# A vision block of patch embedding, selective scan and quantised feed-forward on eight cores: fewer filler matmuls ahead of the first embedding, its two loads cut 4:2 instead of 3:3, the position table moved to the front of each embedding sum

## The chip, the cores and the metric

The kernel runs on all 8 NeuronCores of one Trainium2 chip. Every core works on 16 of the 128 images and exchanges nothing with the others. The time is the device time of the slowest core in microseconds (us). Three timed runs of the kernel before gave 106.62, 106.82 and 106.73 us, median 106.73 us.

Engines are named as in the profile: PE is TensorE (matmul), PEld its weight loads, DVE is VectorE, ACT is ScalarE, POOL is GpSimd, SP is SyncE, which here only issues DMAs and waits for them.

## What is computed

```python
h = conv(x, w, stride 16) + conv_b, as 16 tokens per image of width 192   # patch embedding
h = h + pos_table[pos_ids]                       # one row of the table for each of the 16 tokens
h = concat([cls_tok, h])                         # 17 tokens per image
h = h + mamba(layernorm(h))                      # 192 -> 384, convolution of 4 taps, scan over 17 tokens, 16 states
h = h + bitlinear_ffn(layernorm(h))              # weights of three levels, 512 wide
```

Only the first two lines are touched by the change. A patch has 3 x 16 x 16 = 768 numbers, so the embedding of one token is a sum over six slices of 128 numbers (`KP` = 6). To these the kernel adds a seventh product: a one-hot matrix of 17 rows (16 token places and a row of ones) times a matrix `kind` of 17 rows, which holds the 16 rows of the position table and the convolution's bias.

## The kernel before

The 16 images of a core are worked on in two groups of 8 (`GROUPS`; 128 tokens without the class token, 136 with it). Everything up to the step sizes of the scan is done by group; the scan itself and the feed-forward part are done in three tiles of 6, 5 and 5 images.

Each engine follows a list written out by hand. `PE_BEFORE`, `DVE_BEFORE`, `ACT_BEFORE` and `POOL_BEFORE` say what an engine does ahead of each of the scan's 30 or so units. An entry of `PE_BEFORE` is (step, i, j, bank of PSUM). The engines meet by semaphores. SP issues all the loads in the order of `SP_ORDER`: `in0`, `in1`, `x1`, `wi`, then the four taps of the convolution and the rest. The loads share one queue.

The start of the program on PE, which the change touches, is this:

- `warm` (line 1020 in the profile): matmuls of a tile of ones by itself, whose result nobody reads. The lists have 13 and then 18 of them, 31 in all; a matmul of 32-bit numbers is shown in the trace as two instructions, so there are 62. A `warm` entry with the number 0 issues nothing.
- `emb` (lines 1037 and 1040): the embedding of a group. Group 0 is in two parts. Part 0 waits for `in0` and takes slices 0 to 2; part 1 waits for `in1` and takes slices 3 to 5, and then the product with the one-hot matrix (line 1040), which ends the sum. Group 1 waits for `x1` (the patches of images 8 to 15) and takes all six slices and the one-hot product.
- `in0` and `in1` are two halves of one array: three slices of the patches of group 0 and of the embedding's weights each; behind `in1` stand the small vectors `vec` too. `in0` lies in the last two of nine ring buffers of the scan (`rings`), which the scan fills much later; `in1` lies in `head1`.
- `turnx` (lines 1050, 1052) turns the normalised tokens, `xin` (line 1062) is the first projection, `conv` (line 1087) the convolution with 72 instructions in group 0, `dt` (line 1099) the projection to step sizes, for which PE waits for the convolution's activation (ACT) and the load `dtx` (`wdx`).
- `zero` with a number of matmuls of 0 issues nothing.

Between the embedding and `xin` the tokens are normalised: DVE takes the statistics (line 777), POOL the root (line 497), ACT copies the embedding out of PSUM (line 591), DVE normalises (line 785), PE turns, ACT copies the turned tokens (line 603).

Of the kernel before, what the change touches and what calls it, by code (L numbers as in the profile page):

```python
# [26 lines left out]
CORES, P, BANK = 8, 128, 512  # L27
# [4 lines left out]
HID, HC = 192, 96  # L32
KP = 3 * PATCH * PATCH // P
# [15 lines left out]
NX = GROUPS[0][1] * (T - 1)  # L49
# [19 lines left out]
UNIT = {u: k for k, u in enumerate(UNITS)}  # L69
FIRST = [UNIT[t, 0, 0] for t in range(NT)]  # L70
LAST = [UNIT[t, len(SG[t]) - 1, IC - 1] for t in range(NT)]
RING = 9
PARTS = (((0,), (1,), (2,)), ((0, 1, 2),))

# [5 lines left out]
VECS = 91  # L80
# [36 lines left out]
def left_after_pairs(k):  # L117

    t, i, _ = UNITS[k]
    ns = SG[t][i][1]  # L120
    return ns - ns // 2 if (t, i) in PAIRED else ns
# [6 lines left out]

SP_ORDER = ['in0', 'in1', 'x1', 'wi', 'tap2', 'tap1', 'tap0', 'tap3', 'raw1', 'dtx', 'raw2', 'wo', 'rows']
PE_BEFORE = {  # L130
    0: [("warm", 13, 0, 7), ("warm", 18, 0, 1), ("warm", 0, 0, 7), ("emb", 0, 0, 0), ("emb", 0, 1, 0),
        ("emb", 1, 0, 5), ("turnx", 0, 0, 4), ("turnx", 1, 0, 0), ("xin", 0, 0, 3), ("turnx", 2, 0, 6),
        ("conv", 0, 0, 3), ("conv", 0, 1, 3), ("warm", 0, 0, 7), ("conv", 0, 2, 3), ("conv", 0, 3, 0),
        ("conv", 0, 4, 0), ("conv", 0, 5, 0), ("conv", 0, 6, 3), ("w", 0, 0, 2)],
    1: [("conv", 0, 7, 0), ("conv", 0, 8, 5), ("conv", 0, 9, 5), ("conv", 0, 10, 5), ("conv", 0, 11, 5),
        ("warm", 0, 0, 1), ("dt", 0, 0, 3), ("bc", 0, 0, 1), ("xin", 1, 0, 5), ("dt", 0, 1, 3), ("warm", 0, 0, 7),
        ("dt", 0, 2, 6), ("w", 1, 0, 2)],
    2: [("dterm", 0, 0, 7), ("zero", 0, 0, 7), ("selB", 0, 0, 4), ("selC", 0, 0, 0), ("conv", 1, 0, 1),
        ("zero", 0, 0, 7), ("conv", 1, 1, 1), ("conv", 1, 2, 1), ("conv", 1, 3, 1), ("w", 2, 0, 6)],
    3: [("conv", 1, 4, 1), ("conv", 1, 5, 1), ("w", 3, 0, 5)],  # L140
    4: [("zero", 0, 0, 7), ("conv", 1, 6, 1), ("w", 4, 0, 5)],
# [84 lines left out]
def weighed(k, by_dve):  # L226

    return sum((j in DVE_WEIGHED) == by_dve for j in range(k + 1))
# [71 lines left out]
def vit_block(nc, first0, first1, x1, kinds, w_in, conv_w, w_dtx, w_out, f_in, f_out, rows, out):  # L300
    ctx = ExitStack()
    with ctx:
        def sb(name, shape, dt=F32):
            return ctx.enter_context(nc.sbuf_tensor(name, shape, dt))

        def sem(name):
            return ctx.enter_context(nc.semaphore(name))

        xp1 = sb("xp1", [P, KP, NX])
        rings = sb("rings", [P, RING * BANK])  # L310
        ring = [rings[:, r * BANK:(r + 1) * BANK] for r in range(RING)]
        half = KP // 2
        half_cols = half * (NX + HID)
        head0 = rings[:, (RING - 2) * BANK:(RING - 2) * BANK + half_cols]
        head1 = sb("head1", [P, half_cols + VECS])
        head, vec = (head0, head1), head1[:, half_cols:]
        kind_hot = sb("kind_hot", [KINDS, HID + NX + HID])
        kind, hot, cls = kind_hot[:, 0:HID], kind_hot[:, HID:HID + NX], kind_hot[0:1, HID + NX:]
        wi = sb("wi", [HC, 2, 2 * INNER])
# [53 lines left out]
        def bank(b, n=BANK, rows_=P, off=0):  # L373
            return ps[0:rows_, b * BANK + off:b * BANK + off + n]
# [11 lines left out]
        ready_sem = [sem(f"bank{b}_ready") for b in range(8)]  # L386
# [11 lines left out]
        def take(eng, name, i, j=0):  # L398

            b, _, n, scanned = PLAN[name, i, j]  # L400
            if n:
                eng.wait_ge(free_sem[b], n)
            if scanned:
                eng.wait_ge(S["h_ready"], scanned)
            return b
# [4 lines left out]
        def flat(ap):  # L410
            return ap.rearrange("p a n -> p (a n)")
# [63 lines left out]
        def _(pool):  # L475
# [47 lines left out]
            def weigh_state(k):  # L523
# [6 lines left out]
                else:  # L530
                    pool.wait_ge(S[f"c{t}_loaded"], 16)
                h = ring[k % RING][:, 0:ns * M[t]]
                left = left_after_pairs(k)
# [210 lines left out]
        def _(dve):  # L744
# [95 lines left out]
            def scan(k):  # L840
# [21 lines left out]
                dve.wait_ge(S["decay_ready"], FIRST[TILES_OF[g][0]] + IC * i + c + 1)  # L862
                if k >= RING:
                    dve.wait_ge(S["summed"], SUM_OF[k - RING] + 1)
                dve.tensor_tensor_scan(ring[k % RING][:, 0:n], flat(dec[g][:, c, TILES_OF[g].index(t), s0:s0 + ns, :]),  # L865
# [32 lines left out]
            def scan_out(t):  # L898
                b = PLAN["y", t, 0][0]
                dve.wait_ge(S["summed"], SUM_OF[LAST[t]] + 1)  # L900
                for g in NEEDS[t]:
# [114 lines left out]
        def _(pe):  # L1016
# [7 lines left out]
            def emb(g, h, b):  # L1024

                if h == 0:
                    take(pe, "emb", g, 0)
                    pe.wait_ge(S["in0_loaded"], 16)
                if g == 1:
                    pe.wait_ge(S["x1_loaded"], 16)  # L1030
                to = bank(b, HID, NX)
                for k in range(half * h, half if g == 0 and h == 0 else KP):
                    if k == half:
                        pe.wait_ge(S["in1_loaded"], 16)
                    part, x_at, w_at = head[k // half], k % half * NX, half * NX + k % half * HID
                    x = xp1[:, k] if g == 1 else part[:, x_at:x_at + NX]
                    pe.matmul(to, x, part[:, w_at:w_at + HID], start=(k == 0), stop=False)  # L1037
                if g > 0 or h == 1:
                    pe.wait_ge(S["kinds_loaded"], 16)
                    pe.matmul(to, hot, kind, start=False, stop=True).then_inc(ready_sem[b], 1)  # L1040

            def turnx(e, _, b):
                take(pe, "turnx", e, 0)
# [107 lines left out]
            def state_sum(n, _, b):  # L1151
# [7 lines left out]
                if weighed(last_k, True):  # L1159
                    pe.wait_ge(S["hC_ready"], weighed(last_k, True))  # L1160
                end, left = k + nc_ - 1 == LAST[t], left_after_pairs(k)
                at = k % RING * BANK
# [78 lines left out]
            def ffn_second(t, _, b):  # L1241
# [3 lines left out]
                for c in range(FC):  # L1245
# [4 lines left out]
                last.then_inc(ready_sem[b], 1)  # L1250

            step = {"warm": warm, "emb": emb, "turnx": turnx, "xin": xin, "z": z, "conv": conv, "dt": dt, "bc": bc,
                    "wsum": wsum_total, "bT": b_turned, "turnu": u_turned, "w": inflow, "dterm": dterm, "zero": zeros, "sum": state_sum, "out": out_product,
                    "turn1": turn1, "turn2": turn2, "ffn2": ffn_second,
# [77 lines left out]
```

## Time and profile before

| | before |
|---|---|
| median of the timed runs | 106.73 us (106.62 to 106.82) |
| the profiled execution's own time | 106.86 us |
| span of its slowest core (core 7) | 105.1 us |
| spans of its eight cores | 103.9 to 105.1 us |
| PE busy | 97.2 us (92%) |
| DVE, ACT, POOL busy | 67.2, 64.4, 57.9 us |
| DMA | 10.23 MB, nearly all of it in the first 29 us |

The span is the time from a core's first instruction to its last; the execution's own time has some 1.8 us more around it. PE being busy means that an instruction is in it, a filler as much as any other.

### The profile page before, as it was taken

The page shows a single profiled execution, that of the slowest core. Times are in us where ns is not written, and L with a number is a line of the kernel's source. Part 1 is how long each engine was busy: PE and PEld are TensorE (multiplying, and loading weights), DVE is VectorE, ACT ScalarE, POOL GpSimd, SP SyncE. Part 2 cuts the span into 40 slices and gives each one's busy share as a digit, 9 for nine tenths or more (in the row PEclk, how much of TensorE's full clock was granted, in tenths as well). Part 3 has the DMA queues.
Part 4 walks back from the last instruction along what each step waited for, and adds up shares of the span by engine and source line. Part 5 has one row for each costly group of instructions (what it writes and reads, how often), then busy time and mean ns, then how long its engine had stood idle before and what let it go on. Part 6 is the DMA issues. An engine that isn't in the chain of part 4 may idle for free.

```text
span 105.1 us, 1993 instructions; the slowest of 8 cores (103.9 to 105.1 us)
## 1 busy us (share of the span) xinstructions
PE 97.2 (92%) x638; PEld 82.9 (79%) x638; DVE 67.2 (64%) x162; ACT 64.4 (61%) x168; POOL 57.9 (55%) x77
## 2 busy tenths in 40 slices
PE   5999987999799999999997999999999997787974
PEld 5999866999799999999763567856867697576863
DVE  1020331000048999999899987999989997883970
ACT  4001113404699999999999999997575212556540
POOL 6204421000000099999966999979999994226600
PEclk9999998599999999999999999999999999999999
DMA  1989999998500540000598200000000000000011
GB/s 10 289 218 264 299 339 316 344 315 303 201 19 9 112 163 0 0 6 4 97 182 192 111 0 6 0 0 0 0 0 0 0 3 0 0 0 9 0 30 50
DMA packets 3276, 10.23 MB, mean 97 GB/s; under 512 B 417, under 2 KB 1233, under 8 KB 3138
## 3 DMA queue, kind: packets, MB, share of 16 engines
q1 hardware_dynamic: 3248, 10.07, 33.5%
q8 instruction: 5, 0.08, 0.3%
q10 hardware_dynamic: 18, 0.03, 0.2%
q14 instruction: 5, 0.04, 0.1%
HBM read 9.68 MB, written 0.44 MB: 96 GB/s over the span
## 4 chain that ended last, share of the span: by engine, by line
PE 80%; DVE 11%; ACT 4%; issue 2%; POOL 1%; DVEq 0%; ACTq 0%
PE ps L1087 17%; PE ps L1165 14%; PE ps L1197 13%; PE ps L1020 10%; PE ps L1062 6%; PE ps L1099 4%; PE ps L1037 4%; PE ps L1211 2%; PE ps L1144 2%; DVE sm L987 2%; DVE rings L865 2%; PE ps L1110 1%; PE ps L1228 1%; PE ps L1040 1%; PE ps L1131 1%
## 5 line engine op out<-in xcount | busy, mean ns | idle before, releaser
L534 POOL TENSOR_TENSOR rings<-rings,Cs 128x408 f32<-128x408 f32 (+2 forms) x30 | 32.0, 1076 | 23.4 <-DVE rings L865 23.2
L865 DVE TENSOR_TENSOR_SCAN rings<-dec,ps 128x408 f32<-128x408 f32 (+2 forms) x30 | 30.7, 1050 | 1.2 <-PE ps L1165 0.4
L659 ACT ACTIVATE dec<-dlt,A 128x96 f32<-128x96 f32 (+1 forms) x96 | 28.9, 392 | 0.2 <-ACT cw L638 0.2
L1165 PE MATMUL ps<-rings,ident 128*128 128x255 f32 (+3 forms) x88 | 19.2, 368 | 0.0
L1165 PEld LDWEIGHTS ps<-rings,ident 128*128 128x128 f32 x88 | 15.5, 189 | 4.1 <-issue 1.6
L1087 PE MATMUL ps<-xinT,cw 128*128 128x128 f32 (+2 forms) x144 | 18.2, 289 | 0.2 <-ACT xinT L607 0.2
L1087 PEld LDWEIGHTS ps<-xinT,cw 128*128 128x128 f32 x144 | 17.7, 204 | 0.6 <-ACT xinT L607 0.6
L1197 PE MATMUL ps<-cw 85*128 85x425 f32 (+1 forms) x36 | 15.7, 548 | 1.0 <-DVE rings L865 1.0
L1020 PE MATMUL ps<-ones 128*128 128x128 f32 x118 | 15.4, 293 | 1.1 <-DVE ones L746 1.1
L1020 PEld LDWEIGHTS ps<-ones 128*128 128x128 f32 x118 | 15.1, 208 | 1.3 <-DVE ones L746 1.1
L791 DVE TENSOR_SCALAR xinT<-ps,head 128x136 f32<-128x136 f32 x6 | 1.9, 350 | 13.3 <-PE ps L1099 13.2
L1197 PEld LDWEIGHTS ps<-cw 85*128 85x128 f32 x36 | 6.5, 190 | 4.6 <-issue 4.2
L577 ACT ACT_TABLE_LOAD x6 | 7.7, 1283 | 1.4 <-PEq L1326 1.3
L540 POOL TENSOR_TENSOR rings<-rings 128x204 f32<-128x204 f32 (+1 forms) x12 | 7.9, 662 | 0.9
L855 DVE TENSOR_TENSOR ps<-ps,u 128x408 f32<-128x408 f32 x12 | 6.9, 579 | 0.5
L493 POOL TENSOR_TENSOR sm<-sm,mhalf 85x1 f32<-85x1 f32 (+1 forms) x9 | 5.0, 559 | 4.0 <-DVE sm L769 3.7
L1062 PE MATMUL ps<-xnT,wi 96*128 96x136 f32 x48 | 6.2, 282 | 0.8 <-ACT xnT L603 0.8
L1062 PEld LDWEIGHTS ps<-xnT,wi 96*128 96x128 f32 x48 | 5.8, 190 | 1.0 <-issue 1.0
L619 ACT ACTIVATE xc<-ps,head 128x136 f32<-128x136 f32 x6 | 2.0, 372 | 6.4 <-PE ps L1087 6.4
L1099 PE MATMUL ps<-xc,wdx 128*128 128x136 f32 x36 | 4.9, 286 | 0.6 <-ACT xc L619 0.6
L1099 PEld LDWEIGHTS ps<-xc,wdx 128*128 128x128 f32 x36 | 4.4, 190 | 0.9 <-issue 0.9
L520 POOL TENSOR_SCALAR diag_d<-ident,head 128x128 f32<-128x128 f32 x3 | 1.8, 605 | 5.8 <-DMA head<-first 5.8
(123 smaller groups left out, 118.9 us busy)
## 6 DMA issues: line engine op xcount, KB each, us to landing
cw<-conv_w SPq DMA_DIRECT2D x4, 576.0 KB, 13.4
Cs<-c_rows SPq DMA_DIRECT2D x2, 680.0 KB, 8.1
raw<-f_in SPq DMA_DIRECT2D x1, 1024.0 KB, 17.4
wdx<-w_dtx SPq DMA_DIRECT2D x1, 720.0 KB, 19.0
Cs<-c_rows SPq DMA_DIRECT2D x1, 612.0 KB, 4.8
wi<-w_in SPq DMA_DIRECT2D x1, 576.0 KB, 11.2
row<-rows SPq DMA_DIRECT2D x1, 544.0 KB, 20.1
head<-first SPq DMA_DIRECT2D x1, 525.5 KB, 7.8
```

What stands on the lines that cost most here:

```text
L534: product = pool.tensor_tensor(h, h, flat(Cs[t][:, s0:s0 + ns, :]), ALU.mult)
L540: pool.tensor_tensor(a, a, h[:, left * M[t]:], ALU.add).then_inc(S["pC_ready"], 1)
L577: act.preload_act_table_set(table)
L659: last = act.activation(to, src, ACT.Exp, scale=A[:, c, s:s + 1])
L855: dve.tensor_tensor(chunks(w, ns), chunks(bank(b, n), ns), u[:, c:c + 1, TCOL[t]].to_broadcast([P, ns, M[t]]), ALU.mult).then_inc(S["w_rea ...
L865: dve.tensor_tensor_scan(ring[k % RING][:, 0:n], flat(dec[g][:, c, TILES_OF[g].index(t), s0:s0 + ns, :]), w, 0.0, ALU.mult, ALU.add).then_ ...
L1020: pe.matmul(bank(b, P), ones[:], ones[:], start=True, stop=True)
L1062: last = pe.matmul(bank(b, N[g], P, m * N[g]), wi[:, c, first_col + m * P:first_col + (m + 1) * P], xnT[:, c, COLS[g]], start=(c == 0), st ...
L1087: last = pe.matmul(to, cw[:, tap, c, m * P:(m + 1) * P], src, start=(starts and c == 0), stop=(ends and c == IC - 1))
L1099: last = pe.matmul(bank(b, N[g], P, j * N[g]), wdx[:, c, m * P:(m + 1) * P], xc[:, c, COLS[g]], start=(c == 0), stop=(c == IC - 1))
L1165: last = pe.matmul(bank(b, nc_ * M[t], P, cs[0] * M[t]), ident[:], h[:, :, r * M[t]:(r + 1) * M[t]], start=False, stop=(end and r == left ...
L1197: pe.matmul(bank(b, ns * M[t]), uT[t][0:M[t], c * P:(c + 1) * P], wide_b[t][0:M[t], s0:s0 + ns, :], start=True, stop=True).then_inc(ready_ ...
```

## The change

Five things are edited.

1. The list of PE begins with 9 fillers instead of 31. 5 more stand between the two parts of the embedding of group 0.
2. The cut between `in0` and `in1` moves: `HEADS` = (0, 4, 6), so `in0` has four of the six slices and `in1` two and the vectors. The bytes are the same in sum. `in0` now lies in three ring buffers (6 to 8 of 0 to 8).
3. The one-hot product is the first of each embedding sum and not the last; the last slice's product now ends the sum and sets the semaphore.
4. An entry `zero` of unit 2, with no matmuls in it, moves by three places.
5. On the host the two arrays are cut at the new place.

```diff
+HEADS = (0, 4, KP)
...
-    0: [("warm", 13, 0, 7), ("warm", 18, 0, 1), ("warm", 0, 0, 7), ("emb", 0, 0, 0), ("emb", 0, 1, 0),
...
+    0: [("warm", 9, 0, 7), ("emb", 0, 0, 0), ("warm", 5, 0, 7), ("emb", 0, 1, 0), ("emb", 1, 0, 5),
...
-        half = KP // 2
-        half_cols = half * (NX + HID)
-        head0 = rings[:, (RING - 2) * BANK:(RING - 2) * BANK + half_cols]
-        head1 = sb("head1", [P, half_cols + VECS])
...
+        cols = [(HEADS[h + 1] - HEADS[h]) * (NX + HID) for h in range(2)]
+        spared = RING - math.ceil(cols[0] / BANK)
+        head0 = rings[:, spared * BANK:spared * BANK + cols[0]]
+        head1 = sb("head1", [P, cols[1] + VECS])
...
-                for k in range(half * h, half if g == 0 and h == 0 else KP):
-                    if k == half:
+                if h == 0:
+                    pe.wait_ge(S["kinds_loaded"], 16)
+                    pe.matmul(to, hot, kind, start=True, stop=False)
+                for k in range(HEADS[h], HEADS[1] if g == 0 and h == 0 else KP):
+                    if k == HEADS[1]:
                         pe.wait_ge(S["in1_loaded"], 16)
...
-                    pe.matmul(to, x, part[:, w_at:w_at + HID], start=(k == 0), stop=False)
+                    last = pe.matmul(to, x, w, start=False, stop=(k == KP - 1))
                 if g > 0 or h == 1:
-                    pe.wait_ge(S["kinds_loaded"], 16)
-                    pe.matmul(to, hot, kind, start=False, stop=True).then_inc(ready_sem[b], 1)
+                    last.then_inc(ready_sem[b], 1)
```

This is the start of PE's program before (`ones` is the fillers' operand, `rings` holds `in0`, `head` holds `in1`, `xp` is `x1`, `kind_hot` the one-hot product; the number at the end counts the matmuls):

```order
L1020 MATMUL ps<-ones 128x128 x31
L1037 MATMUL ps<-rings 128x192 x3
L1037 MATMUL ps<-head 128x192 x3
L1040 MATMUL ps<-kind_hot 128x192
L1037 MATMUL ps<-rings,xp 128x192 x3
L1037 MATMUL ps<-head,xp 128x192 x3
L1040 MATMUL ps<-kind_hot 128x192
L1050 MATMUL ps<-ones,xn 96x16 x2
L1052 MATMUL ps<-ident,xn 96x128 x2
```

And the same place with the change:

```order
L1021 MATMUL ps<-ones 128x128 x9
L1035 MATMUL ps<-kind_hot 128x192
L1043 MATMUL ps<-rings 128x192 x4
L1021 MATMUL ps<-ones 128x128 x5
L1043 MATMUL ps<-head 128x192 x2
L1035 MATMUL ps<-kind_hot 128x192
L1043 MATMUL ps<-rings,xp 128x192 x4
L1043 MATMUL ps<-head,xp 128x192 x2
L1055 MATMUL ps<-ones,xn 96x16 x2
L1057 MATMUL ps<-ident,xn 96x128 x2
```

17 fillers are gone, and of the 14 that are left 5 stand behind the first five products of the embedding. From `turnx` on, and on every other engine, the instructions and their order are the same as before, with line numbers 1 to 5 higher.

SP's first loads before (partitions x numbers of 4 bytes):

```order
L449 DMA rings<-first 128x960
L449 DMA head<-first 128x1051
L449 DMA xp<-x 128x768
L449 DMA wi<-w_in 96x1536
L449 DMA cw<-conv_w 128x1152 x4
```

And with the change:

```order
L450 DMA rings<-first 128x1280
L450 DMA head<-first 128x731
L450 DMA xp<-x 128x768
L450 DMA wi<-w_in 96x1536
L450 DMA cw<-conv_w 128x1152 x4
```

The order of the loads stands; 320 numbers per partition (160 KB) go from the second into the first.

## Rows read from the trace of the kernel before

**Rows 1.** Spans and granted TensorE clock of three cores (fastest, late one, slowest).

```profile
core 1: 104.6 us, clock 1.000
core 2: 103.9 us, clock 1.000
...
core 7: 105.1 us, clock 0.984
```

**Rows 2.** The chain that ended last, core 7: start us, us, what.

```profile
1.11 8.60 PE ps L1020 x62
9.71 1.95 PE ps L1037 x12
11.66 0.52 PE ps L1040 x2
12.18 2.15 PE ps L1037 x12
14.32 0.52 PE ps L1040 x2
...
16.25 1.64 PE ps L1062 x12
...
18.52 9.64 PE ps L1087 x72
...
28.70 0.93 PE ps L1099 x6
```

**Rows 3.** The same chain of core 1.

```profile
1.11 9.77 PE ps L1020 x62
...
13.35 2.15 PE ps L1037 x12
...
19.70 8.36 PE ps L1087 x72
28.60 0.93 PE ps L1099 x6
```

**Rows 4.** The same chain of core 2.

```profile
18.80 8.36 PE ps L1087 x72
27.70 0.93 PE ps L1099 x6
```

**Rows 5.** Timeline, core 7: start us, us, engine; in brackets idle time and releaser.

```profile
0.80 0.42 SPq L449 DMA_DIRECT2D rings<-first  x1
...
1.72 0.42 SPq L449 DMA_DIRECT2D xp<-x  x1
...
2.93 3.33 SPq L449 DMA_DIRECT2D cw<-conv_w  x4
...
5.74 0.35 DVE L774 BATCH_NORM_STATS2 stx<-kind_hot 1x6 f32<-1x192 f32 x1 [4.36 <-DMA kind_hot<-kinds]
...
6.97 0.56 SPq L449 DMA_DIRECT2D wdx<-w_dtx  x1
...
9.11 0.24 ACT L585 ACTIVATE A<-head 128x48 f32<-128x48 f32 x1 [6.52 <-DMA head<-first]
```

**Rows 6.** DMA issues, core 7: KB each, median us from issue to landing.

```profile
cw<-conv_w SPq DMA_DIRECT2D x4, 576.0 KB, 13.4
...
wdx<-w_dtx SPq DMA_DIRECT2D x1, 720.0 KB, 19.0
...
head<-first SPq DMA_DIRECT2D x1, 525.5 KB, 7.8
rings<-first SPq DMA_DIRECT2D x1, 480.0 KB, 5.1
xp<-x SPq DMA_DIRECT2D x1, 384.0 KB, 9.6
```

**Rows 7.** Stretches, core 7: length, busy us (instructions) of PE, PEld, DVE, ACT, POOL; PEclk.

```profile
1.00:4.00 3.00, 2.89 (x13) 2.90 (x14) 0.38 (x17) 1.28 (x1) 2.18 (x6) 1.00 0.54 134
4.50:9.00 4.50, 4.50 (x43) 4.50 (x42) 0.53 (x2) 0.00 (x0) 0.00 (x0) 1.00 0.96 247
...
18.00:21.00 3.00, 2.78 (x13) 2.51 (x12) 0.00 (x0) 1.71 (x2) 0.00 (x0) 0.50 0.99 344
```

**Rows 8.** The same of core 1.

```profile
1.00:6.50 5.50, 5.39 (x25) 5.39 (x26) 0.91 (x19) 1.28 (x1) 2.18 (x6) 1.00 0.80 209
```

More of the change, by code:

```diff
@@ L130 @@
 PE_BEFORE = {
-    0: [("warm", 13, 0, 7), ("warm", 18, 0, 1), ("warm", 0, 0, 7), ("emb", 0, 0, 0), ("emb", 0, 1, 0),
-        ("emb", 1, 0, 5), ("turnx", 0, 0, 4), ("turnx", 1, 0, 0), ("xin", 0, 0, 3), ("turnx", 2, 0, 6),
-        ("conv", 0, 0, 3), ("conv", 0, 1, 3), ("warm", 0, 0, 7), ("conv", 0, 2, 3), ("conv", 0, 3, 0),
-        ("conv", 0, 4, 0), ("conv", 0, 5, 0), ("conv", 0, 6, 3), ("w", 0, 0, 2)],
+    0: [("warm", 9, 0, 7), ("emb", 0, 0, 0), ("warm", 5, 0, 7), ("emb", 0, 1, 0), ("emb", 1, 0, 5),
+        ("turnx", 0, 0, 4), ("turnx", 1, 0, 0), ("xin", 0, 0, 3), ("turnx", 2, 0, 6), ("conv", 0, 0, 3),
+        ("conv", 0, 1, 3), ("warm", 0, 0, 7), ("conv", 0, 2, 3), ("conv", 0, 3, 0), ("conv", 0, 4, 0),
+        ("conv", 0, 5, 0), ("conv", 0, 6, 3), ("w", 0, 0, 2)],
     1: [("conv", 0, 7, 0), ("conv", 0, 8, 5), ("conv", 0, 9, 5), ("conv", 0, 10, 5), ("conv", 0, 11, 5),
@@ L137 @@
         ("dt", 0, 2, 6), ("w", 1, 0, 2)],
-    2: [("dterm", 0, 0, 7), ("zero", 0, 0, 7), ("selB", 0, 0, 4), ("selC", 0, 0, 0), ("conv", 1, 0, 1),
+    2: [("dterm", 0, 0, 7), ("selB", 0, 0, 4), ("selC", 0, 0, 0), ("conv", 1, 0, 1), ("zero", 0, 0, 7),
         ("zero", 0, 0, 7), ("conv", 1, 1, 1), ("conv", 1, 2, 1), ("conv", 1, 3, 1), ("w", 2, 0, 6)],
@@ L311, in vit_block @@
         ring = [rings[:, r * BANK:(r + 1) * BANK] for r in range(RING)]
-        half = KP // 2
-        half_cols = half * (NX + HID)
-        head0 = rings[:, (RING - 2) * BANK:(RING - 2) * BANK + half_cols]
-        head1 = sb("head1", [P, half_cols + VECS])
-        head, vec = (head0, head1), head1[:, half_cols:]
+        cols = [(HEADS[h + 1] - HEADS[h]) * (NX + HID) for h in range(2)]
+        spared = RING - math.ceil(cols[0] / BANK)
+        head0 = rings[:, spared * BANK:spared * BANK + cols[0]]
+        head1 = sb("head1", [P, cols[1] + VECS])
+        head, vec = (head0, head1), head1[:, cols[1]:]
         kind_hot = sb("kind_hot", [KINDS, HID + NX + HID])
@@ L1031, in emb @@
                 to = bank(b, HID, NX)
-                for k in range(half * h, half if g == 0 and h == 0 else KP):
-                    if k == half:
-                        pe.wait_ge(S["in1_loaded"], 16)
-                    part, x_at, w_at = head[k // half], k % half * NX, half * NX + k % half * HID
-                    x = xp1[:, k] if g == 1 else part[:, x_at:x_at + NX]
-                    pe.matmul(to, x, part[:, w_at:w_at + HID], start=(k == 0), stop=False)
+                if h == 0:
[3 more added lines that the diff above has]
+                    if k == HEADS[1]:
+                        pe.wait_ge(S["in1_loaded"], 16)
+                    p = k >= HEADS[1]
+                    j, n = k - HEADS[p], HEADS[p + 1] - HEADS[p]
+                    x = xp1[:, k] if g == 1 else head[p][:, j * NX:(j + 1) * NX]
+                    w = head[p][:, n * NX + j * HID:n * NX + (j + 1) * HID]
+                    last = pe.matmul(to, x, w, start=False, stop=(k == KP - 1))
                 if g > 0 or h == 1:
-                    pe.wait_ge(S["kinds_loaded"], 16)
-                    pe.matmul(to, hot, kind, start=False, stop=True).then_inc(ready_sem[b], 1)
+                    last.then_inc(ready_sem[b], 1)
             def turnx(e, _, b):
@@ L1304, in first @@
     def first(x0):
-        cut = [np.split(v, 2, axis=1) for v in (x0, tok_w)]
+        cut = [np.split(v, [v.shape[1] // KP * HEADS[1]], axis=1) for v in (x0, tok_w)]
         halves_ = [np.concatenate([v[h] for v in cut], axis=1) for h in range(2)]
```

## The prediction

> **What bounds the kernel now.** I read the spans of the cores first, then the chain of waits of three cores, then the loads, then short stretches of PE. The spans [rows 1] differ by 1.2 us: 103.9 us in core 2, 104.6 in core 1, 105.1 in core 7, though every core does the same work. The chains [rows 2 to 4] say where the difference arises. The step-size projection (L1099), the first work behind the convolution of group 0, starts at 27.70 us in core 2, 28.60 in core 1 and 28.70 in core 7. From there to the end it is 103.9 - 27.70 = 76.2, 104.6 - 28.60 = 76.0 and 105.1 - 28.70 = 76.4 us. So what comes behind takes the same time wherever it begins, and a core whose front is earlier by up to a microsecond ends earlier by as much. The front decides, and the slowest core's front is what is timed.
>
> The front of core 7 [rows 2] is an unbroken chain on PE: 62 filler instructions to 9.71 us, embedding 0 to 12.18, embedding 1 to 14.84, then the normalisation and the first projection to the convolution's start at 18.52. The reader is to see that the fillers start it, not a load. `in0` lands at 0.80 + 5.1 = 5.9 us, and `in1` is there by 9.1, where ACT is released by it [rows 5, 6]. PE could have begun 3.8 us earlier.
>
> The clock is the other half. The granted-clock column says 1.00 from the start, but the spacing of the fillers says otherwise: 13 instructions from 1.11 to 4 us are 0.22 us each, 43 in 4.5 us are about 0.11 each (the count takes in those cut by the edges) [rows 7]. That is the 1.2 and the 2.4 GHz level. In core 7 the rate doubled at about 4 us, after 2.9 us of unbroken fillers; core 1 has only 25 instructions by 6.5 us [rows 8], so it rose there after some 5.5 us. That is why its 62 fillers take 9.77 us and not 8.60 [rows 3]. Core 7 lost clock once more: 0.50 from 18 to 21 us [rows 7], behind the thin work between 14.84 and 18.52. Its 72 convolution instructions take 9.64 us where cores 1 and 2 take 8.36 [rows 2 to 4]: the fall costs 1.28 us.
>
> **What each part is worth, core 7.** Fillers: the first 9 are 18 instructions. 13 at half rate end at 4 us, 5 at 0.11 end at 4.6 us. In a core that is still at half rate they end at 1.11 + 18 x 0.22 = 5.1 us.
>
> First load: 160 KB more. `head` with its 525.5 KB landed 9.1 - 5.9 = 3.2 us behind `rings` [rows 5, 6], so 160 KB are 3.2 x 160 / 525.5 = 1.0 us, and `in0` lands at 6.9 us. Below, nothing is gained or lost if the landing hangs on the queue's fixed part (5.9); above, 5.1 x 640 / 480 = 6.8 after issue, 7.6. I take 6.9, as the nearest row measures the same queue in the same stretch. `in1` is then the last byte of the same sum and stays at 9.1.
>
> Embedding 0, part 0: ten instructions (one-hot and four slices). A 192-wide one takes 1.95 / 12 = 0.163 us [rows 2], so 1.63 us: 6.9 to 8.5. The class row's statistics are released by the one-hot load at 5.74 [rows 5], so the one-hot product waits for nothing new. Then 5 fillers, 10 x 0.11 = 1.1: 9.6, past `in1`. Part 1, four instructions, 0.65: 10.3 us.
>
> Embedding 1 must wait for `x1`, which lands at 1.72 + 9.6 = 11.3 us [rows 5, 6]. Until now PE came at 12.18 and the load was hidden; it is what is late next. So embedding 1 starts at 11.3, 0.9 us earlier. The order inside the sum costs nothing: seven products before and after, and only which one carries the semaphore changes. The empty `zero` issues nothing.
>
> That is with the clock high. A new thing is PE's pause from 4.6 to 6.9 us, 2.3 us without an instruction. The front of before has no such pause while the clock was new; its nearest stretch is the thin one at 14.84 to 18.52, behind which the clock fell. If the clock falls shortly after PE resumes, most of part 0 runs at half rate, 0.32 us each by the ratio of 0.22 to 0.11. With three of the ten still fast: 0.5 + 7 x 0.32 = 2.7, to 9.6. Six fillers at 0.22 and four at 0.11: 1.8, to 11.4. Part 1: 12.0. That is 0.2 us ahead of 12.18. At half rate throughout it is 6.9 + 3.2 + 2.2 + 1.3 = 13.6. I take 12.0: the gap is long against the 2.9 us of work ahead of it.
>
> The Trainium skill ("TensorE: Matmul & The Clock Gate", Part 1) has the throttled clock as the default, sustained activity as what releases it, and an idle gap as what brings it back; it speaks against this change, since fillers are taken out and a pause put in. The trace agrees as far as it shows: the first fillers are at half rate in core 7 and in core 1. By it alone the embedding would be priced at half rate, by the bare loads at full rate.
>
> From embedding 1 on the rows give fixed lengths: 14.84 - 12.18 = 2.66 for it, 18.52 - 14.84 = 3.68 to the convolution, 8.36 for that at full clock, and 28.70 - 28.16 = 0.54 behind: 15.24 us. As a test, 12.18 + 15.24 + 1.28 for the fall is 28.70, and core 1's 13.35 + 15.24 is 28.59. So core 7's projection starts at 11.3 + 15.24 = 26.5 to 12.0 + 15.24 = 27.2 us, if the clock doesn't fall at the convolution.
>
> **The late-clock core.** Core 1's embedding 1 began at 13.35. Now its fillers end at 5.1 at half rate and it resumes at about 6.2 (its first load is taken as 0.7 us earlier than core 7's, the estimate's other edge). The clock rose after 2.9 to 5.5 us of unbroken work, so at about 10 us, or at 12 at worst. Rising at 10: part 0 to 9.4, three fillers at half and seven at full rate to 10.8, part 1 to 11.4, projection at 26.7. Rising at 12: fillers to 11.6, part 1 to 12.4, projection at 27.7. It gains 0.9 to 1.9 us, more than core 7 without the fall, since 17 fillers at half rate were its price.
>
> **Loads behind.** The convolution would start at 17.0 to 18.3. The four taps are issued from 2.93 on, one each 0.83 us, median 13.4 to land [rows 5, 6]: the middle ones land at about 3.8 + 13 and 4.6 + 13.8, 16.8 to 18.4. The first to be read is the second issued, and the third issued is wanted 1.4 us into the work, so the taps hold a start of 17.0 or later by nothing or a few tenths. `wdx` lands at 6.97 + 19.0 = 26.0, which no core can pass: the most that can be gained is 28.7 - 26.0 = 2.7 us.
>
> **Sum.** The slowest of eight cores starts its projection at about 27.3 (26.5 to 27.7 without a fall). Add 76.4 for the rest and 106.86 - 105.1 = 1.76 around the span: 105.5 us for the profiled execution, against 106.86. The median of the runs shown is 0.13 below that execution, so 105.3.
>
> **Rivals.**
> A. The fall of the clock at the convolution stays or moves to another core. It fell in core 7 before, behind the same thin stretch, which the change only shifts. For: it isn't touched. Against: core 1 and core 2 passed the same stretch at 1.00, and the last products of each sum are now full 128-row ones, closer to the thin stretch. Projection at 27.2 + 1.28 = 28.5, or 27.8 in a core that starts embedding 1 at 11.3: 106.0 to 106.5, say 106.2.
> B. The pause costs nothing, and loads alone hold the front: the slowest core's projection at 26.5, 104.5 us. For: core 7 had high clock by 4 us. Against: core 1 had not.
> C. Slower: the clock, not yet or no longer high at the pause, rises only at about 12 us in a core, and the same core loses it at the convolution. 12.4 + 15.24 + 1.28 = 28.9, and 28.9 + 76.4 + 1.76 = 107.1. It decides once embedding 1 starts later than 12.2 in a core in which the clock falls. If the clock stays low through embedding 1 too (13.6 + 14 x 0.32 = 18.1, 3.3 us late), it is 110. Against: from 6.9 us PE has 7 us without a pause, more than the 5.5 that sufficed before.
> D. The edits cancel, by an `in0` at 7.6 and a fall in the same core: 28.7, no change.
>
> **How the numbers follow.** Forecast 105.3 us: 0.56, with a range of its own of 104.7 to 105.9. A 0.20, B 0.12, C 0.06, D 0.06. Under and about 0.2% (0.2 us) a measurement can't tell this kernel from no change. Faster: 0.56 + 0.12 and nearly all of A, 0.87; same: D with a little of A, 0.07; slower 0.06. B sets the lower end at 104.4, A the upper at 106.5.
>
> **What would show it.** Fillers from 1.1 to 4.6 or 5.1 us; the first `rings` product at 6.2 to 6.9 and released by a DMA; PE idle 1 to 2.3 us ahead of it; ten instructions of part 0 at 0.163 or 0.32 us each; embedding 1 released by `xp` or directly behind part 1, at 11.3 to 12.4; L1104 at 26.5 to 27.7 in the slowest core; the rest still 76.0 to 76.4 us. It is wrong if the rest lengthens, if `in1` or the taps land later, or if the convolution of the slowest core takes 9.6 us again.

## The result, and the profile after

The change made the kernel slower: 107.75 us median (107.5 to 108.34, 4 runs) against 106.71 us, a ratio of 1.0103 with a 95% interval of 1.0083 to 1.0124. The forecast was 105.3 us, the range 104.4 to 106.5. Medians and ranges in this document are over all executions; a ratio leaves out slow ones, in which one die ran at a lower clock than the other (116.94 and 121.85 us further below are two) or which lay over 1.5% above the fastest of their kernel, though in variants with a pause single late cores of their own bring that about too.

| | before | after |
|---|---|---|
| median | 106.71 us | 107.75 us |
| profiled execution's own time | 106.86 us | 107.5 us |
| its slowest core | core 7, 105.1 us | core 3, 105.8 us |
| its fastest core | 103.9 us | 101.6 us |
| PE busy in the slowest core | 97.2 us | 95.7 us |

The spans of the cores, which answer to [rows 1]:

```profile
core 0: 101.6 us, clock 1.000
core 1: 105.6 us, clock 1.000
core 2: 102.1 us, clock 1.000
core 3: 105.8 us, clock 1.000
core 4: 103.2 us, clock 0.983
...
core 6: 105.3 us, clock 1.000
core 7: 105.4 us, clock 1.000
```

The cores used to lie 1.2 us apart; now they lie 4.2 us apart. The fastest gained 2.3 us and the slowest lost 0.7, and only the slowest is timed. The chain of core 3 (start us, us, what), to be read beside [rows 2, 3]:

```profile
0.80 6.70 DMA rings<-first
7.49 0.04 issue
7.54 1.00 PE ps L1035 x2
8.54 2.86 PE ps L1043 x8
11.40 2.13 PE ps L1021 x10
13.53 0.69 PE ps L1043 x4
14.22 0.52 PE ps L1035 x2
...
20.69 8.36 PE ps L1092 x72
...
29.59 0.93 PE ps L1104 x6
```

A load now stands at the head of it, not the fillers (L1021 now). Behind the load the ten instructions of part 0 take 3.86 us and the ten fillers 2.13, 0.213 each: half rate. Only part 1, four instructions in 0.69 us (0.17 each), is at full rate, so the clock rose at about 13.6 us. Embedding 1 starts at 14.22 us; in the slowest core of before it was 12.18, in the one of latest clock 13.35. The rest stands: 105.8 - 29.59 = 76.2 us behind the step-size projection, and 101.6 - 25.50 = 76.1 in core 0, whose projection starts at 25.50.

The same core in stretches (columns as in [rows 7]) shows the pause:

```profile
1.00:5.00 4.00, 3.89 (x18) 3.90 (x18) 0.38 (x17) 1.28 (x1) 2.18 (x6) 1.00 0.65 165
5.50:7.50 2.00, 0.00 (x0) 0.00 (x0) 0.53 (x2) 0.00 (x0) 0.00 (x0) 1.00 0.91 219
8.00:12.50 4.50, 4.50 (x17) 4.06 (x17) 0.37 (x1) 0.48 (x2) 2.29 (x4) 1.00 1.01 258
13.50:16.00 2.50, 2.50 (x15) 2.05 (x14) 0.94 (x3) 0.33 (x1) 0.57 (x1) 1.00 1.07 350
```

18 filler instructions in 4 us, then 2 us with none, then 17 instructions in 4.5 us where [rows 7] have 43. The granted-clock column, third from the end, says 1.00 all the while, as it did at the start of the kernel before. It shows a fall from high to low but not that the clock has not risen yet. Core 4 (like core 5) is the one kind of low clock that it does show, one that had risen among the first fillers and fell soon behind the pause, which lasted until 6.19 us:

```profile
6.00:9.00 3.00, 2.81 (x12) 2.58 (x13) 0.53 (x2) 0.48 (x2) 0.60 (x2) 0.77 0.90 230
9.00:12.00 3.00, 3.00 (x16) 2.69 (x14) 0.63 (x2) 0.00 (x0) 1.69 (x4) 0.66 0.97 239
```

So the pause does not do the same to every core. Six of the eight worked mostly at half rate behind it, after 1.3 to 2.6 us without an instruction; cores 0 and 2, which had 0.7 and 0.9 us, went on at full rate and ended at 101.6 and 102.1 us.

### The profile page after: what moved, and what is told of

The parts are those of the page before. It is cut to its first block, busy times and chain, and to the rows that moved or that the text cites. A ratio compares the mean times of both kernels' runs of the same rounds, so it can differ in the third digit from the quotient of the medians.

```text
span 105.8 us, 1925 instructions; the slowest of 8 cores (101.6 to 105.8 us)
## 1 busy us (share of the span) xinstructions
PE 95.7 (90%) x604; PEld 80.9 (76%) x604; DVE 67.2 (64%) x162; ACT 64.4 (61%) x168; POOL 57.9 (55%) x77
## 4 chain that ended last, share of the span: by engine, by line
PE 74%; DVE 11%; DMA 6%; ACT 4%; issue 2%; POOL 1%; DVEq 0%; ACTq 0%
PE ps L1092 16%; PE ps L1170 14%; PE ps L1202 13%; DMA rings<-first 6%; PE ps L1067 6%; PE ps L1043 5%; PE ps L1104 4%; PE ps L1021 4%; PE ps L1216 2%; PE ps L1149 2%; DVE sm L988 2%; DVE rings L866 2%; PE ps L1035 1%; PE ps L1115 1%; PE ps L1233 1%
## 5 line engine op out<-in xcount | busy, mean ns | idle before, releaser
L1092 PE MATMUL ps<-xinT,cw 128*128 128x128 f32 (+2 forms) x144 | 16.9, 277 | 0.4 <-ACT xinT L608 0.4
L1092 PEld LDWEIGHTS ps<-xinT,cw 128*128 128x128 f32 x144 | 16.5, 191 | 0.7 <-ACT xinT L608 0.7
L1021 PE MATMUL ps<-ones 128*128 128x128 f32 x84 | 13.3, 326 | 1.1 <-DVE ones L747 1.1
L1021 PEld LDWEIGHTS ps<-ones 128*128 128x128 f32 x84 | 12.9, 238 | 1.3 <-DVE ones L747 1.1
L792 DVE TENSOR_SCALAR xinT<-ps,head 128x136 f32<-128x136 f32 x6 | 1.9, 351 | 12.1 <-PE ps L1104 12.1
L498 POOL TENSOR_TENSOR sx<-sx,mhalf 128x1 f32<-128x1 f32 (+1 forms) x3 | 1.7, 561 | 6.0 <-DVE sx L780 6.0
```

Source lines behind the costliest of these rows:

```text
L1021: pe.matmul(bank(b, P), ones[:], ones[:], start=True, stop=True)
L1092: last = pe.matmul(to, cw[:, tap, c, m * P:(m + 1) * P], src, start=(starts and c == 0), stop=(ends and c == IC - 1))
```

## The experiments

Every variant was timed with the kernel before beside it, which gave medians of 106.80 to 106.84 us on the three chips used. "Late" counts core executions with a span of 105.0 us or more, "clock fell" those with a mean granted clock under 0.99. Only one execution of each variant was traced, so the counts say how often a core was late or lost clock, and not where in the kernel.

| variant | cut | one-hot | fillers ahead, between | us, median (range, executions) | late | clock fell |
|---|---|---|---|---|---|---|
| before, beside all of them | 3:3 | last | 31, 0 | 106.83 (106.46 to 107.11 but for one of 121.85, 51) | 74 of 400 | 22 of 400 (without that one) |
| the change, first timing | 4:2 | first | 9, 5 | 107.75 (107.5 to 108.34, 4) | 11 of 32 | 5 of 32 |
| the change again (e7) | 4:2 | first | 9, 5 | 107.59 (105.56 to 108.18, 12) | 26 of 96 | 24 of 96 |
| e6 | 4:2 | last | 9, 5 | 107.24 (105.71 to 108.57, 12) | 14 of 96 | 36 of 96 |
| e5 | 3:3 | first | 9, 5 | 107.13 (104.9 to 107.78, 6) | 5 of 48 | 2 of 48 |
| e1 | 3:3 | last | 9, 5 | 105.09 (104.34 to 106.61, 6) | 0 of 48 | 13 of 48 |
| e2 | 4:2 | first | 31, 0 | 107.04 (106.73 to 107.38, 12) | 28 of 96 | 0 of 96 |
| e3 | 4:2 | first | 17, 5 | 105.16 (104.93 to 105.27, 4) | 0 of 32 | 0 of 32 |
| e11 | 3:3 | first | 17, 5 | 105.15 (104.75 to 105.58, 5) | 0 of 40 | 0 of 40 |
| e8 | 3:3 | last | 17, 5 | 105.85 (104.89 to 105.97, 6) | 0 of 48 | 12 of 48 |
| e4 | 4:2 | first | 14, 0 | 105.70 (104.77 to 108.07, 6) | 1 of 48 | 6 of 48 |
| e10 | 4:2 | first | 14, 5 | 105.51 (104.58 to 105.54 and 116.94, 6) | 4 of 48 | 4 of 48 |
| e12 | 4:2 | first | 17, 0, and 4 ahead of embedding 1 | 105.32 (104.95 to 105.6, 4) | 0 of 32 | 0 of 32 |
| e9, pause put back | 4:2 | first | 9 + 8, 5 | 110.7 (109.06 to 111.07, 6) | 27 of 48 | 7 of 48 |

### The fillers alone, the loads and the order alone, the pause bridged

```diff
# e1_fill_only, on the kernel before
-    0: [("warm", 13, 0, 7), ("warm", 18, 0, 1), ("warm", 0, 0, 7), ("emb", 0, 0, 0), ("emb", 0, 1, 0),
+    0: [("warm", 9, 0, 7), ("emb", 0, 0, 0), ("warm", 5, 0, 7), ("emb", 0, 1, 0),
# on the changed kernel: e2_cut_only, e3_17_5, e4_14_0
-    0: [("warm", 9, 0, 7), ("emb", 0, 0, 0), ("warm", 5, 0, 7), ("emb", 0, 1, 0), ("emb", 1, 0, 5),
+    0: [("warm", 31, 0, 7), ("emb", 0, 0, 0), ("emb", 0, 1, 0), ("emb", 1, 0, 5),
+    0: [("warm", 17, 0, 7), ("emb", 0, 0, 0), ("warm", 5, 0, 7), ("emb", 0, 1, 0), ("emb", 1, 0, 5),
+    0: [("warm", 14, 0, 7), ("emb", 0, 0, 0), ("emb", 0, 1, 0), ("emb", 1, 0, 5),
```

> The kernel before with the fillers of the change alone (9 ahead, 5 between the two parts of embedding 0); the loads stay cut 3:3 and the one-hot product stays last. Theory P (the pause): cores in which the clock has not risen by the ninth filler stay at half rate through embedding 0, so the slowest core loses as in the changed kernel, 107.0 to 107.7 us; the pause is shorter by about 1 us, since the first load lands near 6 us, so it may be the lower end. Theory L (the loads): what costs is the first load of 640 KB landing 1 to 2 us later; with 480 KB the gain forecast appears, 105.0 to 105.6 us.

Measured: 105.09 us; four of six executions at 104.34 to 105.24, two at 106.61. That is theory L's number, and it was the first surprise: the same nine and five fillers gain 1.7 us with the old loads. Theory P isn't refuted, though. Core 1 of the profiled execution, one of the two at 106.61:

```profile
0.80 5.43 DMA rings<-first
6.22 0.04 issue
6.27 2.29 PE ps L1037 x6
8.55 2.00 PE ps L1020 x10
10.55 0.98 PE ps L1037 x6
```

Part 0 is at half rate here as well (2.29 us for six, [rows 2] have 0.163 each), but it has six instructions and not ten, begins 1.3 us earlier than in core 3 of the change, and part 1 starts at 10.55 and not 13.53. It is the slowest core of that execution (104.9 us) for a second reason too: it lost clock again at the first projection and the convolution, where its granted clock was recorded at 0.5 from 17.1 to 20.5 us and the 72 instructions took 9.15 us instead of 8.36.

> The changed kernel with 31 fillers ahead and none between: the 4:2 cut and the one-hot product first, alone. Theory P: 106.5 to 106.9 us, no change, since the fillers reach past both loads (9.7 to 10.9 us) and keep the clock's rise where it was. Theory L: the same unless a later landing passes 9.7 us in a core. A theory S, that the new order inside the sum costs by itself: 107.2 us or more.

Measured: 107.04 us, ratio 1.0022 (1.0009 to 1.0036). A small cost, 0.2 us, that neither P nor L has; S had named it at more. Its size stands in the chains: an embedding 0 whose slices come behind the one-hot product takes 0.52 + 2.15 = 2.67 us (core 3 of this run), against 1.95 + 0.52 = 2.47 in [rows 2]. No core's clock fell in 96 core executions.

> The changed kernel with 17 fillers ahead instead of 9, 5 between as in the change: the fillers reach 6.3 us in a core of early clock and about 7.6 in one of late clock, so there is hardly a pause. Theory P: every core's clock is high by about 6.6 us as before, embedding 1 starts at 10.5 to 11.3 us in the late cores instead of 13.4 to 14.7, and the time is 105.0 to 105.7 us. Theory L: the loads of 640 KB still land late, at up to 7.5 us, and the gain is under 0.5 us, 106.3 or more.

Measured: 105.16 us, ratio 0.9848 (0.9826 to 0.987). Theory P's number, and with the big first load that theory L blames. Its slowest core:

```profile
1.11 6.70 PE ps L1021 x34
7.81 0.52 PE ps L1035 x2
8.32 1.50 PE ps L1043 x8
9.82 1.11 PE ps L1021 x10
10.94 0.65 PE ps L1043 x4
11.59 0.52 PE ps L1035 x2
```

There is no pause in any of its eight cores, everything behind the first fillers is at full rate, and embedding 1 starts at 11.59 us where the slowest core of the change had 14.22.

> The changed kernel's 14 fillers all ahead, none between: as many fillers as in the change, without most of the pause in late cores (28 instructions at 0.22 us reach 7.3 us), with one of about 1 us in early ones. Theory P: the late cores rise by about 7 us, the slowest core gains 1 us or more against the change, 105.0 to 106.3 us. A theory W, that the amount of work counts and not its being unbroken: 107.5 us as in the changed kernel.

Measured: 105.7 us (104.77 to 108.07, 6), in theory P's range and not at W's 107.5. The first pause is nearly gone, but the new one, in which PE waits for `x1` ahead of embedding 1, can cost as much. In core 3 of the profiled execution (start us, us; then stretches):

```profile
8.12 0.81 PE L1043 MATMUL ps<-head 128*128 128x192 f32 x4
10.45 0.56 PE L1035 MATMUL ps<-kind_hot 17*128 17x192 f32 x2 [1.52 <-issue]
10.94 2.26 PE L1043 MATMUL ps<-rings,xp 128*128 128x192 f32 x8
```

```profile
10.50:14.00 3.50, 3.50 (x14) 3.25 (x14) 0.93 (x4) 0.33 (x1) 0.57 (x1) 0.67 1.00 321
```

After 1.5 us without an instruction the clock is at 0.67 on average over the next 3.5 us, and embedding 1's slices take 2.26 instead of 1.57 us.

### Which part of the change makes the pause costly

e1 differs from the change in two things, the cut and the place of the one-hot product. Two runs take them one at a time.

```diff
# e5_33_first, on the changed kernel
-HEADS = (0, 4, KP)
+HEADS = (0, 3, KP)
# e6_42_last, on the changed kernel
-                if h == 0:
-                    pe.wait_ge(S["kinds_loaded"], 16)
-                    pe.matmul(to, hot, kind, start=True, stop=False)
...
-                    last = pe.matmul(to, x, w, start=False, stop=(k == KP - 1))
+                    pe.matmul(to, x, w, start=(k == 0), stop=False)
                 if g > 0 or h == 1:
-                    last.then_inc(ready_sem[b], 1)
+                    pe.wait_ge(S["kinds_loaded"], 16)
+                    pe.matmul(to, hot, kind, start=False, stop=True).then_inc(ready_sem[b], 1)
# e8_b17_5, on the kernel before
+    0: [("warm", 17, 0, 7), ("emb", 0, 0, 0), ("warm", 5, 0, 7), ("emb", 0, 1, 0),
```

> The changed kernel with its loads cut 3:3 again; 9 and 5 fillers and the one-hot product first stay. With the first run of the fillers alone (105.09 us) this splits the difference to the changed kernel in two. Theory G (the cut makes the pause longer, and with two loads' worth of slices in part 0 more of the sum runs at half rate): 105.0 to 105.7 us. Theory K (the one-hot product first, a 17-row product where 128-row ones were, holds back the clock's rise): 107 us or more.

> The changed kernel with the one-hot product last again; 9 and 5 fillers and the 4:2 cut stay. Theory G: 107.0 to 108.0 us, as the changed kernel less the 0.2 us that the order inside the sum cost in the run with 31 fillers. Theory K: 105.0 to 105.7 us.

> The changed kernel itself, on the chip of its neighbours here: 107.5 to 108.0 us under either theory. If it comes out near 106 or below, the chip or the run and not the kernel made the difference to the other variants, and neither theory is shown.

Measured: 107.13, 107.24 and 107.59 us. Neither theory G nor K holds alone: either edit by itself, put on e1, brings the median to 107. Core 1 of e5's profiled execution, its slowest at 105.5 us:

```profile
0.80 6.30 DMA rings<-first
7.14 1.00 PE ps L1035 x2
8.14 2.22 PE ps L1043 x6
10.36 2.13 PE ps L1021 x10
12.49 1.32 PE ps L1043 x6
```

It is core 3 of the change over again, half rate from PE's return until past 13 us, and that although this first load is the small one; it landed at 7.1 us. The kernel before, executed 23 times beside these variants, stayed within 106.46 to 106.97 us, so the chip doesn't spread by itself in this way. The counts of cores say more than the medians. Late cores are 0 of 48 in e1, 5 of 48 with the one-hot product first, 14 of 96 with the 4:2 cut, 26 of 96 with both. The chip is as slow as its slowest of eight cores, so a chance of one in ten per core already spoils more than half of the executions: e5 has four of six at 107 or more. How firm this is differs. The cut's part stands on 96 core executions. That of the one-hot product stands on six executions a side and on where the line is drawn: with "late" from 104.5 us on it is 5 of 48 against 3 in e1, which also ran on another chip than e5, e6 and e7 (the kernel before took 106.80 us on both). That its first load merely landed late is not excluded either, since it took up to 6.3 us from issue in the traced execution of e5 and up to 5.8 in that of e1, with the same 480 KB. e7 also shows that the change's own time is spread: three executions of twelve took 105.56, 106.83 and 107.25 us, which alone would put the change 0.6% ahead of the kernel before, where all twelve put it 0.7% behind. The execution of 105.56 is the traced one, and in it luck can be seen: cores 0 and 1 had a pause of 1.5 and 1.2 us behind nine fillers at half rate, as cores 6 and 7 of the change had, and went on at full rate. Nor does the length of the pause settle it: in e6, cores 0 and 4 had 0.6 us of it and stayed at half rate until about 10.6 us.

> The kernel before (3:3 cut, one-hot product last) with 17 fillers ahead and 5 between the parts. If an unbroken start is what counts and the early landing of the small first load is of no use then, this is 104.8 to 105.2 us: the 105.16 of the changed kernel with 17 and 5 fillers, less the 0.2 us of the order inside the sum. If the fillers beyond nine only delay the embedding, it is slower than the nine and five of the first run by 0.5 us or more, 105.6.

Measured: 105.85 us, ratio 0.9894 (0.9864 to 0.9924), 0.7 above e3 and not under it. In the traced execution the cause is in core 5, the slowest, at the convolution (stretch, then the chain):

```profile
18.00:21.00 3.00, 3.00 (x17) 3.00 (x18) 0.00 (x0) 0.99 (x1) 0.00 (x0) 0.60 0.96 308
```

```profile
15.50 1.65 PE ps L1062 x12
...
17.79 9.62 PE ps L1087 x72
```

It is the fall that core 7 had before [rows 2, 7]: 9.62 instead of 8.36 us. The other executions bear it out: the five with a core of low mean clock took 105.76 to 105.97 us, the one without took 104.89.

### The pause by itself, and what else could be gained

```diff
# e9_hold, on the changed kernel; hold is a wait of PE for in0 and nothing else
+    0: [("warm", 9, 0, 7), ("hold", 0, 0, 7), ("warm", 8, 0, 7), ("emb", 0, 0, 0),
+        ("warm", 5, 0, 7), ("emb", 0, 1, 0), ("emb", 1, 0, 5),
...
+            def hold(_, __, b):
+                pe.wait_ge(S["in0_loaded"], 16)
# e10_14_5 and e12_17_0_4, on the changed kernel; e11_33_17_5 is e3 with HEADS = (0, 3, KP)
+    0: [("warm", 14, 0, 7), ("emb", 0, 0, 0), ("warm", 5, 0, 7), ("emb", 0, 1, 0), ("emb", 1, 0, 5),
+    0: [("warm", 17, 0, 7), ("emb", 0, 0, 0), ("emb", 0, 1, 0), ("warm", 4, 0, 7), ("emb", 1, 0, 5),
```

> The changed kernel with 17 fillers ahead, as in the run of 105.16 us, but with PE's wait for the first load put behind the ninth, so that 9 fillers, the pause, 8 fillers and then the embedding follow. The instructions are those of the 17 and 5 variant; only the pause comes back. Theory P (an unbroken start is what raises the clock, and a pause undoes part of it): late cores begin the embedding at half rate again, and with 8 more fillers behind the load the slowest core is as late as in the changed kernel or later, 107.3 to 109 us. Theory W (the amount of work counts): 105.2 to 106 us, with the fillers behind the load at the high rate.

Measured: 110.7 us, 5.5 above e3, which has the same instructions in the same order. The only difference is where PE waits. Even the fastest execution of e9 (109.06) is 3.8 us above the slowest of e3 (105.27), and the median lies above theory P's range too. Core 6, the slowest of the profiled execution:

```profile
1.11 3.67 PE L1022 MATMUL ps<-ones 128*128 128x128 f32 x18 [1.11 <-DVE ones L748]
6.71 3.10 PE L1022 MATMUL ps<-ones 128*128 128x128 f32 x16 [1.93 <-DMA rings<-first]
9.74 1.00 PE L1039 MATMUL ps<-kind_hot 17*128 17x192 f32 x2
10.67 2.93 PE L1047 MATMUL ps<-rings 128*128 128x192 f32 x8
```

Here the clock had risen within the first fillers (18 in 3.67 us, against 4.21 where it had not), was lost right behind a pause of 1.9 us, and was still low for the slices at 10.67. Theory W falls. A part of the 5.5 us has nothing to do with the clock: eight fillers now stand behind the load instead of ahead of it. Cores 0 and 4 show how much, whose clock was high about 1 us or less after PE's return: they ended at 103.5 us, against 102.0 to 103.2 in e3. The rest goes with the cores at half rate: the other six ended at 105.5 to 107.3 us.

> The changed kernel with 14 fillers ahead instead of 9 and 5 between: 28 instructions reach 6.1 to 7.3 us, so the pause is at most about 1 us in most cores. Theory P: 104.8 to 105.2 us, up to 0.3 us under the 17 and 5 variant, if no core's pause is long enough; if the pause that is left (up to 1.3 us where the load lands at 7.5 us) still holds a core at half rate, single executions of 106 us or more and a median above 105.2.

> The changed kernel with 17 fillers ahead, none between the parts and 4 between embedding 0 and 1, where PE otherwise waits for x1. Embedding 0 ends 1.1 us earlier than with 17 and 5, embedding 1 starts when x1 lands (9 to 11.3 us) or 0.2 us earlier than with 5. Theory P: 104.7 to 105.2 us. If embedding 1 still waits for x1 long enough, its pause brings back the fall of the clock seen in two cores of the variant with 14 and 0, and the median is 105.5 us or more.

Measured: 105.51 us (104.58 to 105.54 and one of 116.94, 6) and 105.32 us, ratio 0.9857 (0.9836 to 0.9878). Neither gets under e3. With 14 fillers the first load still came late in one core of the profiled execution (7.5 us from issue), which then started embedding 1 at 12.1 us. Its clock had risen at about 4.3 us, among the fillers, and stayed high through a pause of 2.3 us: all that followed ran at full rate. So the pause alone doesn't settle what a core does, here either.

> The changed kernel with 17 and 5 fillers and the loads cut 3:3. It separates what the 4:2 cut is worth once nothing waits for the first load: 105.1 to 105.3 us, no difference to 105.16, since both loads land under the fillers. It also separates the order inside the sum from the run of the kernel before with 17 and 5 fillers (105.85 us, where 12 of 48 core executions lost clock at the convolution): with the one-hot product first I expect no core below full clock. A cut that matters would show as 105.5 us or more.

Measured: 105.15 us, ratio 0.9836 (0.9817 to 0.9856), as e3. Without a pause the cut is worth nothing in either direction, and no core's clock fell. e3 and e11 beat both kernels by 1.6 us or more: the best version found is the changed kernel with 17 fillers in the place of 9.

## Why the prediction was wrong

It named the mechanism and bet against it: the slower case was rival C, with a chance of 0.06.

- **The front decides, the rest is 76.0 to 76.4 us**: right. 76.1 and 76.2 us in cores 0 and 3.
- **The first fillers**: right, 18 instructions of 0.21 to 0.22 us, and 5.0 to 5.3 us for their end in late cores.
- **The first load in the late core**: mis-sized. I had 6.2 us, taking core 1 as 0.7 us earlier than core 7; it landed at 7.5 in core 3 and 7.2 in core 1. In core 7, whose estimate was 6.9, it was 6.6. The load of 640 KB took 5.1 to 6.8 us by core where that of 480 KB had taken 4.7 to 5.3 in the kernel before (core 7 in [rows 6]); its size isn't all of it, as the 480 KB of e5 took 4.7 to 6.3. The late landing is 1.3 us of the 1.8 us that embedding 1 of the slowest core starts later than my worst case (14.22 against 12.4).
- **Part 0 at half rate**: 3.86 us and not 3.2, since the first two instructions behind the wait take 1.00 us of the chain. They are the one-hot product, which I had priced like a slice at 0.163 us each, though [rows 2] have it at 0.52 / 2 = 0.26 with the clock high. That makes the rest of the 1.8 us: 0.7, less the 0.2 that fillers and part 1 were shorter.
- **The step that failed: "rising at 10, or at 12 at worst", and with it embedding 1 at 11.4 to 12.4 us in the late core.** I took the 2.9 to 5.5 us of unbroken fillers after which the clock had risen in the kernel before and started that count anew at PE's return. In core 3 it stayed low from 7.54 to about 13.6 us, 6.0 us, and in cores 6 and 7 from 6.6 to about 13.5, 6.9 us. Those two show the step apart from the load: theirs landed at 6.6 us, earlier than the 6.9 that I had for core 7, and still embedding 1 starts at 13.8 us and they end at 105.3 and 105.4. Without cores 1 and 3 the execution would have come to about 105.4 + 1.7 = 107.1 us by this estimate, no faster than the kernel before.
- **How many cores are late: left out.** By the spacing of the fillers, five of eight cores (0, 1, 3, 6 and 7) were still low at the end of the nine, and four of them stayed low behind the pause. The kernel before showed that this was to be expected, had I taken all its cores: in four of eight the rise came after the ninth filler and in two more during it. I worked out one late core and one early, and put the sum at 27.3 us between them, though the time is the latest of eight; it was 29.59.
- **Rival A, the fall at the convolution**: not needed. In the traced execution all the slow cores of the change did the convolution in 8.36 us. The fall did come in traced cores of e1, e6 and e8, which have the one-hot product last; the prediction had named its new place among the reasons against A, and there it was right.
- **Rival C**: its place was right and its chance too low. It wanted a fall at the convolution on top; the late rise alone did it. The bound of 13.6 us for embedding 1 at half rate throughout stood in the text for core 7; for core 3 with its load at 7.5 the same sum gives 14.2, what was measured. That the figures meet is luck: part 0 took 0.7 us more than the 3.2 of the sum, and part 1, at full rate again, 0.6 less than its 1.3. It was priced and then not counted as a way to get slower.
- **The order inside the sum costs nothing**: nearly. With 31 fillers it costs 0.2 us (e2). With the pause it may cost more (e5), and with 17 and 5 fillers it gained 0.7 (e11 against e8).

The same part of the Trainium skill that the prediction cites ("TensorE: Matmul & The Clock Gate", Part 1) also says that the moment of the rise varies from run to run of the same kernel. The trace agrees, over cores too: between 4 and 6.6 us in the eight cores of one execution of the kernel before, by the spacing of its fillers. With eight cores and a maximum over them it is the upper end that counts.

What stays open: why one core stays at half rate behind the pause and another with the same pause does not; whether the one-hot product at the head of the sum really goes with a later rise in the pausing variants (e5 against e1, 5 late cores of 48 against none, at a first load that landed later); and why it goes with no fall at the convolution in the others. No run took the product's 17 rows or its length apart.

## What to carry to other kernels

Fillers ahead of the first real matmul are priced by where they end against the load and not by their number: too many delay the work, too few leave a pause, and the pause costs more than the eight fillers that bridge it. Those are 16 instructions, 1.8 us at full rate and 3.4 at half, most of it spent while PE would wait for the load anyway; with them the changed kernel went from 107.6 to 105.2 us (e7, e3). Look at every core of the profile, since the time is the latest of eight: a change that moved the median core from 104.5 to 103.5 us (over the executions of the first timing) lost 1 us because it spread them. And test the parts of a bundle in pairs too: here each of two edits cost at most 0.2 us without the pause, and each went with most of the loss where the pause was, though for the one-hot product the evidence is thin.

## What the runs showed of the hardware

- After a pause of 1.3 to 2.6 us behind nine fillers, six of eight cores of the changed kernel ran TensorE at the low one of its two levels, in cores 6 and 7 for 6.9 us of further unbroken work. Two cores of e7 came back at the high level from pauses of 1.2 and 1.5 us. With the instructions of e9 and no pause (e3), all eight traced cores were at the high level behind 7.8 us, and no span of 32 passed 103.5 us.
- The granted-clock column reads 1.00 at the start while the spacing of equal matmuls is 0.21 to 0.22 us instead of 0.11: until the clock first rises, the column does not show it, and only the spacing tells.
- With the one-hot product of 17 rows at the end of each embedding sum, the clock fell in 12 of 48 core executions of e8, at the convolution in both of those that were traced; with it at the head none of 40 fell in e11, which has the same cut and the same fillers. No run shows why.
